# A two-layer image block on eight cores: tail spread ahead of the weighing, norms clamped on GpSimd, one tail tap moved to TensorE

## The chip, the cores and the metric

The kernel runs on the 8 cores of one Trainium2 chip, the same program on each, with one image of the batch per core. The cores don't talk to each other. The time is in device microseconds and is that of the slowest core; lower is better. A core has TensorE (matmuls; PE in the profile, its weight loads PEld), VectorE (DVE), ScalarE (ACT), GpSimd (POOL) and SyncE (SP, which issues the DMAs here). The engines run in parallel and wait for one another through semaphores.

## What is computed

The input is (8, 192, 32, 32) in float32. Two layers follow one another, each as `x = x + layer(group_norm(x))`. The first is a shifted-window attention block with an MLP. The second, in which the change lies, is channel attention with a local branch (H = W = 32, N = 1024, 8 heads of 24 channels):

```python
qkv = dwconv(einsum('bchw,oc->bohw', layernorm(x), w_qkv), w_dw, None, 1)   # 3x3, depthwise
q, k, v = split(qkv, 3, axis=1)                     # each (b, heads, Ch, N) below
qn = q / maximum(norm(q), 1e-12);  kn = k / maximum(norm(k), 1e-12)
attn = relu(einsum('bhcn,bhdn->bhcd', qn, kn) * temperature)
# local pooling: channel quarter i of v is pooled to sz x sz (1, 3, 5, 7) and resized back to 32 x 32
LP = relu(concatenate([resize(Pr @ v[:, quarter] @ Pc) for sz in (1, 3, 5, 7)]))
HP = concatenate([dwconv(v[:, :72], conv3), dwconv(v[:, 72:144], conv5), dwconv(v[:, 144:], conv7)])
out = Ch ** -0.5 * (attn @ v) + qn * HP + LP
out = einsum('bchw,oc->bohw', out, w_proj)
```

## The kernel before

192 channels don't fit 128 partitions, so everything is in a main part (channels 0 to 127) and a tail (the other 64). The tail's work is spread over two halves of the image on partitions 0 to 63 and 64 to 127. An image half has 16 x 32 = 512 pixels, which is one PSUM bank of float32.

Each engine has its program written out by hand, in one function per engine, and runs it strictly in that order. The code near the change, in the second layer, engine by engine:

**VectorE.** It makes the depthwise convolution of q and k tap by tap, then the *tail taps*: the 7x7 filter on the tail of v has 49 taps, of which VectorE makes the first `V_TAPS` (24), GpSimd adds `N_G` (13) that ScalarE multiplied (`products`), and TensorE makes the remaining ones (`T_TAPS`, 12) as matmuls with diagonal weights (`diag_tail`). VectorE's tail taps run in two alternating chains in PSUM (L1541 to L1545), in banks 2 and 0, which the code calls `("sums", 0)` and `("sums", 1)`. Behind tap 13 it multiplies the pooled values (L1599), and behind tap 19 it waits for ScalarE's three sums of squares (`sq_ready`) and clamps them from below (`ssq`, L1602). Then come 8 *inner taps* of the main part (L1574 to L1580, semaphore `taps_i`, again in banks 2 and 0), the sum with TensorE's share and the product with q (L1620, L1622, in `hp_vector`), the attention weights `a` (L1586 to L1596, from the gram matrix), the pooled main part added (L1628), and the tail's own combination into `tails` (L1631 to L1640).

**TensorE.** In this order: `tail_taps()` (diag_tail), the pooling of v, the first inner taps, the edge taps, `gram` (q times k, block by block), `spread_pooled()` (two matmuls that resize the pooled main part, `up_m,pooled`), `weigh_projection()` (the attention weights times the output projection, `late_constants,a`, which waits for all of `a`), `spread_tail()` (the pooled tail resized, two matmuls of 64 columns), and then the output projection's terms: `hp_vector`, `v_padded` with `gt_main` and `gt_tail`, and `tails`. `spread_tail()` writes bank 4, in which the gram matrix was, and so waits for VectorE to have read it.

**GpSimd.** It adds the 16 half-image products of the last q/k tail convolution (L577) and then the 13 tail products (L587). Behind the add number `INV_AFTER` (n == 6, the seventh) it waits for VectorE's clamp and raises the squares to the power -0.5 (`inv`, L591).

**ScalarE.** It makes the products, the squares (`square`, L1131), and the copies out of the banks, and scales the weighed projection into `gt_main`, `gt_tail` and `tail_weights` once the weighing is done.

All matmuls go through one helper, so their line is L596.

Of the kernel before, what the change touches and what calls it, by code (L numbers as in the profile page):

```python
# [16 lines left out]
ALU = mybir.AluOpType  # L17
# [20 lines left out]
LN_EPS, NORM_EPS = 1e-5, 1e-12  # L38
# [4 lines left out]
QR, TC = HR // 2, W + 2  # L43
SR, SC = HR + 6, W + 6

V_TAPS, N_G = 24, 13
NV_INNER = 4
V_LAST1 = (V_TAPS - 2) // 2 * 2 + 1
G_TAPS = list(range(V_TAPS, V_TAPS + N_G))
# [159 lines left out]
def swin_and_channel_attention(nc, x, first_in, wqkv_in_d, w1_in_d, wl_in_d, late_in, wp1_in, pool_in, up_in, chmask_in, y):  # L209
    ctx = ExitStack()  # L210
    with ctx:  # L211
        def sb(name, shape, dt=F32, stack=ctx):
            return stack.enter_context(nc.sbuf_tensor(name, shape, dt))

        def sem(name):
            return ctx.enter_context(nc.semaphore(name))
# [111 lines left out]
        ssq = sb("ssq", [128, 3], F32, l1s)  # L328
# [15 lines left out]
        ps = Banks(banks, [sem(f"bank{i}_full") for i in range(8)], [sem(f"bank{i}_free") for i in range(8)])  # L344
# [6 lines left out]
        ps.add((3,), [("edges",)])  # L351
        ps.add((4,), [("pool",), ("gram",)])
        ps.add((1, 5), [("vt", j) for j in range(4)] + [("qkt", b) for b in range(8)] + [("lp", 0, 0), ("lp", 0, 1)])
        ps.add((4,), [("lp", 1)])
        ps.add((2, 0), [("sums", 0), ("sums", 1)])
        ps.add((3,), [("gt",)])
        ps.add((6, 7, 5), [("y", 0), ("y", 1), ("y", "tail")])

# [27 lines left out]
        var_ready = sem("variances_ready")  # L386
# [11 lines left out]
        taps_i = sem("hp_taps")  # L398
        taps_h = [sem("hp_tail_taps0"), sem("hp_tail_taps1")]
        sq_ready = sem("norms_squared")  # L400
# [92 lines left out]
            sy.wait_ge(y_stored, 16 * n)  # L493

        N_LATE = 5
        INV_AFTER = 6

        @block.gpsimd
        def _(gp):
            chain = Chain(gp, g_chain)  # L500
# [79 lines left out]
            for n in range(len(G_TAPS)):  # L580
                gp.wait_ge(products_ready, n + 1)
                if n == 0:
                    for i in range(2):
                        ps.wait_taken(gp, ("tt", i))
                else:
                    gp.wait_ge(products_added, n)
                gp.tensor_tensor(acc, acc, products[n % RING], ALU.add).then_inc(products_added, 1)  # L587
                if n == INV_AFTER:

                    gp.wait_ge(var_ready, 15)  # L590
                    gp.tensor_tensor(inv[:, :], ssq[:, :], neg_half[:, 0:3], ALU.pow).then_inc(inv_ready, 1)  # L591

        @block.tensor
        def _(pe):
            def mm(dst, lhsT, rhs, start=True, stop=True):
                return pe.matmul(dst, lhsT, rhs, start=start, stop=stop, skip_group_check=True)  # L596
# [292 lines left out]
            def gram(hp):  # L889

                acc = ps.claim(pe, ("gram",))
                pe.wait_ge(taps_q, 18)
                pe.wait_ge(taps_k, 18)
                pe.wait_ge(taps_kq, 16)
                for b in range(9):
                    if b < 8:
                        use = ("qkt", b)
                        bank = ps.claim(pe, use)
                        for i, t in enumerate((K0, KQ, Q0)):
                            flat = img[t][:, 4 * b:4 * b + 4, :].rearrange("p row col -> p (row col)")  # L900
                            last = pe.transpose(bank[:, 128 * i:128 * i + 128], flat, ident)
                        last.then_inc(ps.filled(use), 1)
                    if b in GRAM_INNER:
                        k = INNER_FIRST + GRAM_INNER.index(b)
                        inner_taps(hp, (k,))
                    if b >= 1:
                        n = b - 1
                        ps.wait_taken(pe, ("qkt", n))
                        t = tok[:, n % 2, :]

                        mm(acc[:, 0:D0W], t[:, 256:384], t[:, 0:D0W], start=(n == 0), stop=(n == 7))
                        last = mm(acc[:, C:C + C - D1S], t[:, 128:256], t[:, D1S:C], start=False, stop=(n == 7))
                        last.then_inc(tok_used if n < 7 else ps.filled(("gram",)), 1)

            def weigh_projection():

                bank = ps.claim(pe, ("gt",))
                pe.wait_ge(a_ready, 3)
                mm(bank[:, 0:C], a0[:, 0:C0], wps[:, 0, :], stop=False)
                mm(bank[:, 0:C], a1[:, 0:C0], wps[:, 1, :], start=False)  # L920
                for k, a in enumerate((a0, a1)):
                    for own in (slice(0, 64), slice(64, 128)):
                        last = mm(bank[own, C:2 * C], a[:, C0:C], wps[:, k, :], start=(k == 0), stop=(k == 1))
                last.then_inc(ps.filled(("gt",)), 1)

            def spread_pooled():
                ps.wait_taken(pe, ("pool",))
                for hf in HALVES:
                    use = ("lp", 0, hf)
                    mm(ps.claim(pe, use)[:, :], pooled[:, 0:C0], up_m[:, HT * hf:HT * hf + HT]).then_inc(ps.filled(use), 1)  # L930
            def spread_tail():
                bank = ps.claim(pe, ("lp", 1))
                for hf in HALVES:
                    last = mm(bank[64 * hf:64 * hf + 64, :], pooled[:, C0:C], up_m[:, HT * hf:HT * hf + HT])
                last.then_inc(ps.filled(("lp", 1)), 1)
# [64 lines left out]
            sums = ps.claim(pe, ("edges",))  # L1000
            pe.wait_ge(edges_copied, 64)
            edge_taps(hp, sums)
            gram(hp)
            spread_pooled()
            weigh_projection()
            spread_tail()

            tail_terms = lambda hf: tail_w[:, hf, :], lambda hf: tails[:, hf, :]
            terms = lambda hf: wps[:, 0, :], lambda hf: hpd[:, HR * hf:HR * hf + HR, :]
# [268 lines left out]
        def _(dve):  # L1278
            chain = Chain(dve, v_chain)
# [52 lines left out]
            def lower_weights(what):  # L1332

                _, dst, src, gamma = weights[what]
                for kt in range(2):
                    dve.wait_ge(s_upper, split_at(what) - 1 + kt)
                    dve.scalar_tensor_tensor(dst[:, 2 * kt + 1, :], src[:, kt, :], gamma[:, kt:kt + 1], dst[:, 2 * kt, :].bitcast(F32),
                                             ALU.mult, ALU.subtract).then_inc(s_split, 1)
# [220 lines left out]
            def tail_taps(k0, k1):  # L1559
                for k in range(k0, k1):  # L1560
                    tail_tap(k)
# [36 lines left out]
            tail_taps(0, POOL_AT)  # L1598
            dve.tensor_tensor(pooled[:, :], ps.wait_full(dve, ("pool",))[0:NPOOL, 0:C], chmask[:, :], ALU.mult).then_inc(ps.freed(("pool",)), 1)  # L1599
            tail_taps(POOL_AT, SQUARES_AT)  # L1600
            dve.wait_ge(sq_ready, 3)
            dve.tensor_scalar(ssq[:, :], ssq[:, :], NORM_EPS * NORM_EPS, None, ALU.max).then_inc(var_ready, 1)  # L1602
            tail_taps(SQUARES_AT, V_TAPS)

            for i in range(2):
# [160 lines left out]
```

## Time and profile before

| | before |
|---|---|
| time, median of 3 runs | 187.76 us (187.37 to 189.91) |
| time of the profiled execution | 188.0 us |
| its spans, cores 0 to 7 | 180.2, 180.1, 184.1, 180.8, 181.1, 183.7, 181.0, 186.0 us |
| their mean granted clock | 0.996, 1.000, 0.991, 0.998, 1.000, 0.991, 1.000, 0.972 |
| busy in core 7: PE, DVE, ACT, POOL | 166.5 (90%), 143.6 (77%), 100.7 (54%), 78.7 (42%) us |
| chain that ended last, core 7 | PE bank L596 7%, DVE 4% |

The profile is of the slowest core, 7, unless a row is said to be of another. A span goes from a core's first instruction to its last. The page cuts it into 40 slices of 4.65 us; a digit is the busy share in tenths, and PEclk is the TensorE clock that was granted, in tenths of full speed. Two lines of the page show where the last 15 us differ from the rest:

```profile
PE   0289989999998999999989899899999999959991
PEclk9999999999999999999999999999999999985599
```

### The profile page before, as it was taken

To read this page: it belongs to the slowest core of one execution; us is meant where nothing else is said; L and a number is where in the kernel's file an instruction comes from. 1 tells how busy PE (TensorE), PEld (TensorE's weight loads), DVE (VectorE), ACT (ScalarE), POOL (GpSimd) and SP (SyncE) were. 2 spreads that over 40 slices of the span, in tenths; PEclk is the share of its full clock that TensorE was granted. 3 is DMA by queue.
4 is the path that set the end of the run, shared out by engine and by line. 5 is a ranking of instruction groups with operands and counts; after the bars stand their busy time and mean duration, and the time that the engine had idled before them with its cause. 6 is when DMAs were issued, how large, how long until landed. Compare 5 with 4: busy or idle time off the path is not lost. (4 is left out here: it accounts for less than half of the span.)

```text
span 186.0 us, 3733 instructions; the slowest of 8 cores (180.1 to 186.0 us)
## 1 busy us (share of the span) xinstructions
PE 166.5 (90%) x1392; PEld 119.4 (64%) x1392; DVE 143.6 (77%) x334; ACT 100.7 (54%) x215; POOL 78.7 (42%) x142
## 2 busy tenths in 40 slices
PE   0289989999998999999989899899999999959991
PEld 0275668799887988886877788674676335733230
DVE  0639948499989899697866839999999999994123
ACT  2075384537964967161003865697989948823000
POOL 8111699901603040007004600049999889820000
PEclk9999999999999999999999999999999999985599
DMA  6999200000000000000000000201178000000005
GB/s 148 275 320 299 73 2 4 5 0 4 4 0 4 0 0 4 2 0 0 0 4 0 0 0 0 66 5 28 36 177 173 0 0 4 0 0 0 0 0 169
DMA packets 2627, 8.38 MB, mean 45 GB/s; under 512 B 393, under 2 KB 542, under 8 KB 2610
## 3 DMA queue, kind: packets, MB, share of 16 engines
q1 hardware_dynamic: 2610, 8.15, 16.2%
q8 instruction: 11, 0.18, 0.4%
q14 instruction: 6, 0.05, 0.1%
HBM read 5.17 MB, written 0.79 MB: 32 GB/s over the span
## 5 line engine op out<-in xcount | busy, mean ns | idle before, releaser
L596 PE MATMUL bank<-first_constants 128*128 128x128 f32 x94 | 14.0, 301 | 8.1 <-DMA first_constants<-in_first 8.1
L526 POOL TENSOR_TENSOR rs<-ve,neg_half 128x2 f32<-128x2 f32 x12 | 8.5, 706 | 23.7 <-DVE ve L1318 23.2
L577 POOL TENSOR_TENSOR image<-image,h 128x512 f32<-128x512 f32 x8 | 10.8, 1366 | 17.8 <-ACT h L1189 17.8
L596 PEld LDWEIGHTS bank<-first_constants 128*128 128x128 f32 x94 | 12.7, 211 | 8.7 <-DMA first_constants<-in_first 8.1
L1545 DVE SCALAR_TENSOR_TENSOR bank<-vt_padded,first_constants,bank 128x512 f32<-128x512 f32 x21 | 14.1, 746 | 0.0
L1107 ACT ACTIVATE hid<-bank,bias 128x512 f32<-128x512 f32 x12 | 8.1, 685 | 8.3 <-PE bank L596 8.1
L1523 DVE SCALAR_TENSOR_TENSOR image<-raw,first_constants,image 128x512 f32<-128x512 f32 x16 | 11.8, 809 | 0.1
L577 POOL TENSOR_TENSOR image<-image,hp 128x512 f32<-128x512 f32 x8 | 10.0, 1266 | 0.0
L587 POOL TENSOR_TENSOR hp_tail<-hp_tail,h 128x512 f32<-128x512 f32 x7 | 9.5, 1353 | 0.9
L596 PE MATMUL bank<-both,w1s 128*128 128x512 f32 x24 | 9.3, 390 | 0.0
L1027 ACT ACTIVATE h<-X,gnb,grs 128x512 f32<-128x512 f32 x2 | 1.5, 808 | 14.5 <-POOL gnb L519 14.5
L1523 DVE SCALAR_TENSOR_TENSOR bank<-raw,first_constants,bank 128x512 f32<-128x512 f32 x14 | 9.3, 751 | 0.0
L1437 DVE TENSOR_TENSOR hid_lower<-hid,hid_upper 128x512 fp32r<-128x512 f32 x12 | 8.3, 692 | 0.4
L517 POOL TENSOR_TENSOR grs<-gve,neg_half 128x2 f32<-128x2 f32 x2 | 1.4, 706 | 16.0 <-DVE gve L1309 16.0
L587 POOL TENSOR_TENSOR hp_tail<-hp_tail,hp 128x512 f32<-128x512 f32 x6 | 7.7, 1276 | 1.1 <-ACT hp L1221 0.6
L596 PE MATMUL bank<-raw_v,diag_v 64*64 64x512 f32 x36 | 7.9, 588 | 0.0
L596 PE MATMUL bank<-raw_v_swapped,diag_v 64*64 64x512 f32 x36 | 7.9, 588 | 0.0
L1401 DVE TENSOR_REDUCE mx<-bank 128x8 f32<-128x512 f32 x8 | 5.5, 685 | 3.1 <-PE bank L596 3.0
L596 PE MATMUL bank<-nc_tail,wls 128*128 128x512 f32 x20 | 7.8, 390 | 0.0
L596 PE MATMUL bank<-up,w1s 128*128 128x512 f32 x24 | 7.5, 395 | 0.0
L561 POOL MEMSET raw_vt_quarters<- 128x680 f32 x1 | 0.7, 671 | 15.9 <-DVE hid_upper L1435 15.9
L1645 DVE TENSOR_TENSOR X<-bank,X 64x512 f32<-64x512 f32 x2 | 1.4, 688 | 7.6 <-PE bank L596 7.6
(277 smaller groups left out, 530.9 us busy)
## 6 DMA issues: line engine op xcount, KB each, us to landing
late_constants<-in_late SPq DMA_DIRECT2D x1, 996.0 KB
w_in<-in_w SPq DMA_DIRECT2D x1, 768.0 KB, 10.5
wqkv_in<-in_wqkv SPq DMA_DIRECT2D x1, 704.0 KB, 8.4
wl_in<-in_wl SPq DMA_DIRECT2D x1, 640.0 KB, 12.2
v_edges<-v_padded SPq DMA_DIRECT2D x2, 315.0 KB, 5.6
v_edges<-v_padded SPq DMA_DIRECT2D x2, 288.0 KB, 4.6
X<-in_x SPq DMA_DIRECT2D x1, 512.0 KB, 5.2
out_y<-X SPq DMA_DIRECT2D x2, 256.0 KB, 2.5
```

Source lines behind the costliest of these rows:

```text
L517: chain.done(gp.tensor_tensor(grs[:, :], gve[:, :], neg_half[:, 0:2], ALU.pow))
L526: chain.done(gp.tensor_tensor(rs[:, h, own], ve[:, h, own], neg_half[:, own], ALU.pow))
L577: gp.tensor_tensor(dst, dst, image(products[n % RING]), ALU.add).then_inc(taps_kq, 1)
L587: gp.tensor_tensor(acc, acc, products[n % RING], ALU.add).then_inc(products_added, 1)
L596: return pe.matmul(dst, lhsT, rhs, start=start, stop=stop, skip_group_check=True)
L1027: return act.activation(dst, src, ACT.Identity, bias=shift, scale=scale)
L1107: act.activation(hid[:, n % GELU_RING, :], ps.wait_full(act, step)[:, :], ACT.Gelu, bias=bias[:, 4 + m:5 + m]).then_inc(ps.freed(step), 1)
L1401: chain.done(dve.tensor_reduce(mx[:, h, r, :], bank, AX_X, ALU.max))
L1437: dve.tensor_tensor(hidl[:, h, m, :], own, hidu[:, h, m, :].bitcast(F32), ALU.subtract).then_inc(hidl_ready, 1)
L1523: op = dve.scalar_tensor_tensor(dst, pix, vec[:, col:col + 1], acc, ALU.mult, ALU.add)
L1545: op = dve.scalar_tensor_tensor(dst, pix, w, acc, ALU.mult, ALU.add)
L1645: dve.tensor_tensor(pix, ps.wait_full(dve, ("y", "tail"))[64 * hf:64 * hf + 64, :], pix, ALU.add).then_inc(y_ready, 1)
```

## The change

Four things are changed. (1) `V_TAPS` is 23 instead of 24, so VectorE makes one tail tap less; the 13 taps of ScalarE and GpSimd move on by one, and TensorE has 13 instead of 12, with one more diagonal matrix made by GpSimd early in the first layer. (2) The clamp of the squares is GpSimd's, just ahead of its power, and both stand behind its fifth add instead of its seventh; GpSimd waits for ScalarE's squares itself. (3) `spread_tail()` stands ahead of `weigh_projection()` and writes bank 2, the one of `("sums", 0)`, instead of bank 4. (4) Since VectorE's inner taps use bank 2, TensorE waits ahead of it for all 8 of them (`taps_i`).

```diff
-V_TAPS, N_G = 24, 13
+V_TAPS, N_G = 23, 13
...
-        ps.add((4,), [("lp", 1)])
         ps.add((2, 0), [("sums", 0), ("sums", 1)])
+        ps.place[("lp", 1)] = ps.place[("sums", 0)]
...
-        INV_AFTER = 6
+        INV_AFTER = 4
...
                 if n == INV_AFTER:
 
-                    gp.wait_ge(var_ready, 15)
+                    gp.wait_ge(sq_ready, 3)
+                    chain.done(gp.tensor_scalar(ssq[:, :], ssq[:, :], NORM_EPS * NORM_EPS, None, ALU.max))
+                    chain.wait()
                     gp.tensor_tensor(inv[:, :], ssq[:, :], neg_half[:, 0:3], ALU.pow).then_inc(inv_ready, 1)
...
             gram(hp)
             spread_pooled()
+            pe.wait_ge(taps_i, 2 * NV_INNER)
+            spread_tail()
             weigh_projection()
-            spread_tail()
...
             tail_taps(POOL_AT, SQUARES_AT)
-            dve.wait_ge(sq_ready, 3)
-            dve.tensor_scalar(ssq[:, :], ssq[:, :], NORM_EPS * NORM_EPS, None, ALU.max).then_inc(var_ready, 1)
             tail_taps(SQUARES_AT, V_TAPS)
```

The rows below are the engines' instructions in the order in which they stand in the program, with a count where equal ones follow one another; line numbers behind the edits are higher by two or three in the changed kernel.

TensorE behind the gram matrix, in the kernel before (`up_m,pooled` 128 wide is the first spread, 64 wide the tail's, `late_constants,a` the weighing):

```order
L596 MATMUL bank<-up_m,pooled 128x512 x2
L596 MATMUL bank<-late_constants,a 128x192 x2
L596 MATMUL bank<-late_constants,a 64x192 x4
L596 MATMUL bank<-up_m,pooled 64x512 x2
L596 MATMUL bank<-hp_vector,late_constants 128x512 x2
```

and in the changed one:

```order
L598 MATMUL bank<-up_m,pooled 128x512 x2
L598 MATMUL bank<-up_m,pooled 64x512 x2
L598 MATMUL bank<-late_constants,a 128x192 x2
L598 MATMUL bank<-late_constants,a 64x192 x4
L598 MATMUL bank<-hp_vector,late_constants 128x512 x2
```

The tail's two matmuls have moved from behind the weighing to ahead of it.

VectorE from the pooled values to the inner taps, in the kernel before (`ssq` is the clamp):

```order
L1599 TENSOR_TENSOR pooled<-bank,chmask 84x192
L1545 SCALAR_TENSOR_TENSOR bank<-vt_padded,first_constants,bank 128x512 x6
L1602 TENSOR_SCALAR ssq<-ssq 128x3
L1545 SCALAR_TENSOR_TENSOR bank<-vt_padded,first_constants,bank 128x512 x4
L1545 SCALAR_TENSOR_TENSOR hp_tail<-vt_padded,first_constants,bank 128x512
L1607 TENSOR_TENSOR hp_tail<-bank,hp_tail 128x512
```

and in the changed one:

```order
L1602 TENSOR_TENSOR pooled<-bank,chmask 84x192
L1548 SCALAR_TENSOR_TENSOR bank<-vt_padded,first_constants,bank 128x512 x8
L1548 SCALAR_TENSOR_TENSOR hp_tail<-vt_padded,first_constants,bank 128x512
L1548 SCALAR_TENSOR_TENSOR bank<-vt_padded,first_constants,bank 128x512
L1608 TENSOR_TENSOR hp_tail<-bank,hp_tail 128x512
```

The clamp is gone and ten taps are left where eleven stood.

GpSimd in its tail adds, in the kernel before:

```order
L587 TENSOR_TENSOR hp_tail<-hp_tail,h 128x512 x2
L587 TENSOR_TENSOR hp_tail<-hp_tail,hp 128x512
L591 TENSOR_TENSOR inv<-ssq,neg_half 128x3
L587 TENSOR_TENSOR hp_tail<-hp_tail,hp 128x512
L587 TENSOR_TENSOR hp_tail<-hp_tail,h 128x512 x2
```

and in the changed one:

```order
L587 TENSOR_TENSOR hp_tail<-hp_tail,h 128x512
L591 TENSOR_SCALAR ssq<-ssq 128x3
L593 TENSOR_TENSOR inv<-ssq,neg_half 128x3
L587 TENSOR_TENSOR hp_tail<-hp_tail,h 128x512
L587 TENSOR_TENSOR hp_tail<-hp_tail,hp 128x512 x2
```

The clamp is new here, and both it and the power stand two adds earlier.

## Rows read from the trace of the kernel before

**Rows 1.** The cores: span, mean granted TensorE clock.

```profile
core 0: 180.2 us, clock 0.996
...
core 2: 184.1 us, clock 0.991
...
core 5: 183.7 us, clock 0.991
...
core 7: 186.0 us, clock 0.972
```

**Rows 2.** Timeline, TensorE, core 7: start, us, engine, line, instruction, idle before it.

```profile
162.32 1.93 PE L596 MATMUL bank<-up_m,pooled 84*128 84x512 f32 x4
166.31 3.10 PE L596 MATMUL bank<-late_constants,a 128*128 128x192 f32 x12 [2.06 <-DVE a L1596]
169.19 1.92 PE L596 MATMUL bank<-up_m,pooled 84*64 84x512 f32 x4
171.04 5.30 PE L596 MATMUL bank<-hp_vector,late_constants 128*128 128x512 f32 x8
```

**Rows 3.** Timeline, TensorE, core 0, the same stretch.

```profile
162.22 1.93 PE L596 MATMUL bank<-up_m,pooled 84*128 84x512 f32 x4
165.07 1.69 PE L596 MATMUL bank<-late_constants,a 128*128 128x192 f32 x12 [0.92 <-DVE a L1596]
166.59 1.03 PE L596 MATMUL bank<-up_m,pooled 84*64 84x512 f32 x4
167.55 2.99 PE L596 MATMUL bank<-hp_vector,late_constants 128*128 128x512 f32 x8
...
173.35 2.94 PE L596 MATMUL bank<-tails,tail_weights 128*64 128x512 f32 x8
```

**Rows 4.** Windows, core 7: busy PE, PEld, DVE, ACT, POOL; clock, DMA, GB/s.

```profile
170.00:173.00 3.00, 3.00 (x7) 0.93 (x4) 1.38 (x2) 1.11 (x4) 0.00 (x0) 0.50 0.00 0
```

**Rows 5.** Timeline, TensorE: three rows of core 2, then one of core 4.

```profile
163.58 1.93 PE L596 MATMUL bank<-up_m,pooled 84*128 84x512 f32 x4
167.57 3.10 PE L596 MATMUL bank<-late_constants,a 128*128 128x192 f32 x12 [2.07 <-DVE a L1596]
...
171.55 2.99 PE L596 MATMUL bank<-hp_vector,late_constants 128*128 128x512 f32 x8
...
166.02 1.69 PE L596 MATMUL bank<-late_constants,a 128*128 128x192 f32 x12 [2.06 <-DVE a L1596]
```

**Rows 6.** Timeline, VectorE: two rows of core 7, then one of core 0.

```profile
150.09 1.27 DVE L1602 TENSOR_SCALAR ssq<-ssq 128x3 f32<-128x3 f32 x1
151.28 2.72 DVE L1545 SCALAR_TENSOR_TENSOR bank<-vt_padded,first_constants,bank 128x512 f32<-128x512 f32 x4
...
149.99 0.15 DVE L1602 TENSOR_SCALAR ssq<-ssq 128x3 f32<-128x3 f32 x1
```

**Rows 7.** Timeline, TensorE, core 7: first tail tap; first instruction behind them.

```profile
132.03 0.38 PE L596 MATMUL bank<-vt_padded,diag_tail 64*64 64x256 f32 x1
...
137.44 0.33 PE L880 MATMUL bank<-first_constants,hp_vector 128*128 128x128 f32 x1
```

**Rows 8.** Timeline, GpSimd, core 7.

```profile
12.90 0.19 POOL L519 TENSOR_TENSOR gnb<-gnm,grs 128x2 f32<-128x2 f32 x1
...
150.06 2.70 POOL L587 TENSOR_TENSOR hp_tail<-hp_tail,h 128x512 f32<-128x512 f32 x2
...
154.31 0.86 POOL L591 TENSOR_TENSOR inv<-ssq,neg_half 128x3 f32<-128x3 f32 x1
...
162.51 1.53 POOL L587 TENSOR_TENSOR hp_tail<-hp_tail,h 128x512 f32<-128x512 f32 x1
```

**Rows 9.** Timeline, VectorE, core 7, behind the inner taps.

```profile
161.01 0.69 DVE L1620 TENSOR_TENSOR hp_vector<-bank,hp_vector 128x512 f32<-128x512 f32 x1
...
165.70 0.23 DVE L1594 TENSOR_SCALAR a<-a 128x144 f32<-128x144 f32 x1
...
167.40 0.68 DVE L1631 TENSOR_TENSOR hp_tail<-hp_tail 128x512 f32<-128x512 f32 x1
```

## The prediction, made before the result was known

> **What bounds the kernel now.** I read five views in this order.
>
> *The cores.* The time is that of the slowest core. In the profiled execution core 7 has a span of 186.0 us, core 2 184.1, while core 0 needs 180.2 for the same program [rows 1]. So the first question is what 6 us separates core 7 from core 0.
>
> *The chain that ended last and TensorE's timeline at the end of core 7.* From the spreading of the pooled values on, TensorE runs in one line to the end. It starts `up_m,pooled` at 162.32, then sits idle 2.06 us until VectorE has the attention weights `a` (L1596), weighs the projection at 166.31, and only then spreads the pooled tail (169.19), although its input is that of the first spread [rows 2]. The same groups in core 0 [rows 3]: idle 0.92 us, weighing 1.69 us instead of 3.10, tail spread 1.03 instead of 1.92, the `hp_vector` terms 2.99 instead of 5.30.
>
> *The windows of core 7.* Between 170 and 173 TensorE is busy throughout at a granted clock of 0.50 [rows 4]: 1.2 GHz instead of 2.4. What the engine did before was to idle for 2.06 us. Core 2 shows the same wait (2.07) and a slow weighing (3.10), but its `hp_vector` terms start 3.98 us later and run at full speed again, so there the fall was short; core 5 is like it. Core 4 idled 2.06 too and kept the clock (weighing 1.69), and core 6 with it [rows 5]. A gap near 2.1 us is thus a draw in which a core loses nothing, about 1.5 us (3.98 against core 0's 2.48), or about 4.6 (4.73 against 2.48, and 5.30 against 2.99). The gap of 0.92 us cost core 0 nothing; cores 1 and 3 idle as long and keep the clock too.
>
> *VectorE's timeline.* Why is the gap 0.92 in one core and 2.06 in another? The clamp of the three squared norms (L1602, 128x3) took 0.15 us in core 0 and 1.27 us in core 7 [rows 6]; its next tap starts 1.19 us after its start. A pair of GpSimd adds starts at 150.06, the clamp at 150.09, and it lasts about as long as the first of them [rows 6, 8]. VectorE is never idle from there to the attention weights, so the 1.1 us arrive whole at TensorE's wait.
>
> So two things set the end: VectorE's row of work up to `a`, and TensorE's clock behind the wait for it.
>
> **The change part by part.**
>
> *One tail tap from VectorE to TensorE.* VectorE's four taps from 151.28 take 2.72 us and follow one another every 0.66 us [rows 6]: `a` is ready 0.66 us earlier. TensorE's 12 taps take from 132.03 to 137.44, 0.45 us each [rows 7]; a thirteenth delays everything behind it by 0.45 us. ScalarE, which copies their bank, and GpSimd, which adds ScalarE's products, shift with it. The one more diagonal that GpSimd makes is a small multiply early in the first layer, ahead of its long wait for TensorE's last projection there: nothing.
>
> *The clamp to GpSimd.* VectorE loses 1.19 us in cores 2, 4, 5, 6, 7 and 0.1 in cores 0, 1, 3. On GpSimd the nearest row is a 128x2 multiply of 0.19 us; the upper bound is the present 1.27, a whole operation of the other engine waited for [rows 6, 8]. I take 0.2, since nothing in the 128x2 row says that it waits. Either is hidden: `inv` was ready at 155.17 and comes about two adds earlier now, while VectorE first needs it at 161.01 - 1.85 = 159.2 [rows 8, 9]. The squares are what the present clamp waits for, and VectorE isn't idle ahead of it at 150.09, so they are there for GpSimd's fifth add too, and the new wait costs nothing. GpSimd's adds all shift by 0.45 with ScalarE, and the clamp's 0.2 comes on top, less the 0.3 us that GpSimd waits for a product now: the last add would run from about 162.9 to 164.4 instead of 162.51 to 164.04. VectorE takes its result at L1631, at 167.40 - 1.85 = 165.5 [rows 9]. With 1.27 us for the clamp the two would meet, and behind that TensorE asks for `tails` last of all.
>
> *The tail spread ahead of the weighing, in bank 2.* It no longer needs the bank of the gram matrix, so it needn't wait for `a`. Its new wait (all eight inner taps of VectorE) is met before L1620 starts, at 159.2, and TensorE gets there at 164.6. Its 0.96 us at full clock (start to start, core 0) fills the gap.
>
> *Sum.* `a` is ready for TensorE in core 7 at 166.31 - 0.66 - 1.19 = 164.46; in core 0 at 165.07 - 0.66 - 0.1 = 164.3. TensorE gets to the weighing at the start of the first spread + 0.45 + 1.86 (1.93 less the 0.07 by which groups overlap) + 0.96: core 7 165.59, core 0 165.49, core 2 166.85. So **TensorE doesn't wait for VectorE any more**, with about 1.1 us to spare, and there is no gap behind which the clock could fall. Weighing to `hp_vector` terms is then 2.48 - 0.96 = 1.52 us. Span by core:
> core 0: (165.49 - 165.07) - 0.96 = -0.54, so 179.7.
> core 7: (165.59 - 166.31) - (171.04 - 166.31 - 1.52) - (5.30 - 2.99) = -0.72 - 3.21 - 2.31 = -6.24, so 179.8.
> core 2: -0.72 - (171.55 - 167.57 - 1.52) = -0.72 - 2.46 = -3.18, so 180.9.
> Core 5 (183.7) loses 3.1 like core 2 and comes to 180.6; cores 4 and 6, with the gap but without the fall, lose 0.72 + 0.96 = 1.7; cores 1 and 3 are like core 0. All stay below core 2.
> Core 2 is now the slowest, because it came to the first spread at 163.58 and core 0 at 162.22, a lag from earlier in the program that the change leaves. The slowest span falls from 186.0 to 180.9. This execution's time was 188.0, 2.0 above its span, and it stands 0.2 above the median of the runs shown (187.76). So **188.0 - 5.1 = 182.9 us**, 2.6% under the median.
>
> *A rule that speaks against it.* GpSimd's last add would run from about 162.9 to 164.4, and VectorE's clamp of `a` (L1594, 128x144, now 0.23 us at 165.70, behind GpSimd's end [rows 8, 9]) comes at 165.70 - 1.85 = 163.85, inside it. If it has to wait as the clamp at 150.09 did, it costs 0.5 us, and `a` is ready at 165.0 in core 7, still ahead of 165.59. The Trainium skill, "SBUF — State Buffer", section "Who interferes with whom", says that such a single-input vector instruction in SBUF and a GpSimd instruction share one pair of ports under an exclusive lock, and that who starts second blocks fully; the 1.27 us of [rows 6] agrees. By that rule the wait of 0.5 us would come, where the 0.23 us of the row has none; the slack covers it.
>
> **The rivals.**
>
> *The clock still falls, briefly (10%).* For it: the fall in cores 2, 5 and 7 is a draw, and something less than a gap may do. Against: the three cores with 0.92 us of idling have 1.00 throughout. A short fall costs core 2 what it cost before, 1.4 to 1.5 us: 184.4.
>
> *The gap stays (9%).* VectorE could meet GpSimd twice, at L1594 and at L1596, each for a whole add of 1.3 to 1.5 us, so that `a` is ready at 164.46 + 2.8 = 167.3 (two waits of 1.4) in core 7 against 165.59. That is a gap of 1.7, the draw is on again, and a long fall (4.6 us) returns in some core: 182.9 + 1.7 up to 188, no change. Against: the two follow one another in 0.27 us, and GpSimd has one add left there. That the change doesn't do what it says comes to the same: if a gap of 2 us had another cause than `a`, the long fall stays and the time is 187 to 188.
>
> *Slower (5%).* The new order puts more narrow work (the tail spread, 64 columns wide, then the weighing) in one row. If the clock fell at it and stayed down to the end, the groups from the tail spread on, which take core 0 from 166.59 to 176.29 plus 1.52 for the weighing = 11.2 us, would take near 21.6 (core 7 shows 2.9, 1.85 and 5.2 at half clock for the first three, and twice the full-clock time is the bound for the rest). That is 10.4 us more, 193.3 in core 2. It is slower by over 2% only if over 8.6 us of that is paid. Core 7's fall, the longest here, paid 4.6, and core 0 did the same work with 1.00 throughout.
>
> **How the numbers follow.** The forecast has 76%: 181.8 to 184.0. The low end is the sum without core 2's lag (1.3 us, if no core starts so late: 181.6, rounded up since some core will lag a little); the high end adds a microsecond for what I hid. The range must leave out no more than 2 in 10, so it reaches over the short fall: 181.8 to 185.5. Two per cent is about what a measurement of this kernel can tell from no change: under 184.0 is faster, over 191.5 slower. Faster is the forecast less its upper edge, 75%; same is both falls, 20%; slower 5%.
>
> **What would show it.** Right: TensorE starts the weighing within 0.1 us of the tail spread's end in every core, with no idle time put down to `a`; the weighing takes 1.69 us and the `hp_vector` terms 2.99 in all eight cores; mean clocks are at 0.99 or above; 13 taps on TensorE take 5.9 us; `inv` is ready near 153 to 154; the slowest core is simply the one that was late at the first spread. Wrong: an idle stretch before the weighing, a clock of 0.50 in any core's last 20 us, L1594 (now renumbered by 3) at over 1 us, or a first spread that starts more than 0.45 us later than before against the core's own earlier stages.

## The result, and the profile after

| | before | after |
|---|---|---|
| time, median of 4 runs | 187.89 us (187.37 to 189.91) | 182.94 us (182.35 to 183.05) |
| ratio | | 0.974, 95% interval 0.970 to 0.977 |
| profiled execution | 188.0 us | 183.05 us |
| spans, cores 0 to 7 | see the table of before | 179.5, 179.7, 180.8, 180.8, 180.9, 179.7, 181.0, 180.7 us |
| lowest clock of a core | 0.972 | 0.995 |

The kernel is 2.6% faster; 182.9 us was forecast. An execution in which the cores of one die are longer at a lower clock would usually be set aside as slow, but the kernel before has such falls of its own (17 of its 18 executions with the long fall below would go), so every execution is counted here, and without them the ratio of the changed kernel is 0.981 and 0.988 in the two groups below where it ran again. The slowest core is now 6. The views of it that answer to those of before follow, beginning with the cores ([rows 1]).

```profile
core 0: 179.5 us, clock 0.995
...
core 2: 180.8 us, clock 1.000
...
core 5: 179.7 us, clock 0.998
core 6: 181.0 us, clock 1.000
core 7: 180.7 us, clock 0.999
```

Core 7 was 5.8 us slower than core 0; now all eight lie within 1.5 us. The page's slices of TensorE and its clock no longer end in 5599:

```profile
PE   0097989999999899999998989989999999999991
PEclk9999999999999999999999999999999999999999
```

TensorE's timeline in core 6, behind the gram matrix ([rows 2, 3]), then a window of it (columns as in [rows 4]):

```profile
163.92 2.94 PE L598 MATMUL bank<-up_m,pooled 84*128 84x512 f32 x8
166.79 1.72 PE L598 MATMUL bank<-late_constants,a 128*128 128x192 f32 x12
168.44 2.99 PE L598 MATMUL bank<-hp_vector,late_constants 128*128 128x512 f32 x8
171.36 2.02 PE L598 MATMUL bank<-v_padded,gt_main 128*128 128x512 f32 x4
173.32 1.10 PE L598 MATMUL bank<-v_padded,gt_tail 128*64 128x512 f32 x4
174.25 2.94 PE L598 MATMUL bank<-tails,tail_weights 128*64 128x512 f32 x8
```

```profile
170.00:173.00 3.00, 3.00 (x9) 0.87 (x8) 0.66 (x1) 0.25 (x2) 0.00 (x0) 1.00 0.00 0
```

Both spreads are one group of 8 matmuls now, the weighing follows without an idle time in brackets, and the clock of the window is 1.00 where it was 0.50. All eight cores read like this. The tail taps in core 6 ([rows 7]): 13 x 0.451 = 5.86 us.

```profile
133.20 0.38 PE L598 MATMUL bank<-vt_padded,diag_tail 64*64 64x256 f32 x1
...
139.06 0.33 PE L882 MATMUL bank<-first_constants,hp_vector 128*128 128x128 f32 x1
```

VectorE in core 6 ([rows 6, 9]): the second inner tap, the first product with q, the two clamps of `a`, and what comes behind them.

```profile
155.46 0.75 DVE L1581 SCALAR_TENSOR_TENSOR bank<-v_padded,first_constants,edge_sums 128x512 f32<-128x512 f32 x1
...
160.97 1.17 DVE L1623 SCALAR_TENSOR_TENSOR hp_vector<-hp_vector,inv,image 128x512 f32<-128x512 f32 x1
...
164.93 0.23 DVE L1597 TENSOR_SCALAR a<-a 128x144 f32<-128x144 f32 x1
165.19 1.22 DVE L1599 TENSOR_SCALAR a<-a 64x72 f32<-64x72 f32 x1
166.45 1.29 DVE L1629 SCALAR_TENSOR_TENSOR hp_vector<-bank,hp_vector 128x512 f32<-128x512 f32 x2
```

GpSimd in core 6 ([rows 8]):

```profile
152.91 0.22 POOL L591 TENSOR_SCALAR ssq<-ssq 128x3 f32<-128x3 f32 x1
153.22 0.88 POOL L593 TENSOR_TENSOR inv<-ssq,neg_half 128x3 f32<-128x3 f32 x1
154.07 1.28 POOL L587 TENSOR_TENSOR hp_tail<-hp_tail,h 128x512 f32<-128x512 f32 x1
155.49 3.25 POOL L587 TENSOR_TENSOR hp_tail<-hp_tail,hp 128x512 f32<-128x512 f32 x2
158.89 2.70 POOL L587 TENSOR_TENSOR hp_tail<-hp_tail,h 128x512 f32<-128x512 f32 x2
161.74 3.21 POOL L587 TENSOR_TENSOR hp_tail<-hp_tail,hp 128x512 f32<-128x512 f32 x2
165.09 1.27 POOL L587 TENSOR_TENSOR hp_tail<-hp_tail,h 128x512 f32<-128x512 f32 x1
```

These two lists hold what was not forecast. L1599 takes 1.22 us instead of 0.20, in all eight cores. It starts 0.10 us behind GpSimd's last add (165.09) and ends at 166.41, 0.05 behind the end of that add. So `a` is ready 2.49 us behind the start of the first spread, and TensorE comes to the weighing 2.87 behind it. From the end of the last clamp to a waiting weighing it takes 0.14 us (the clamp of the first run below ends at 164.60 and its weighing starts at 164.74), so **0.24 us is to spare**.

### The profile page after: what moved, and what is told of

It is laid out like the page before. It is cut to its first block, busy times and chain, and to the rows that moved or that the text cites. A ratio compares the mean times of both kernels' runs of the same rounds, so it can differ in the third digit from the quotient of the medians.

```text
span 181.0 us, 3750 instructions; the slowest of 8 cores (179.5 to 181.0 us)
## 1 busy us (share of the span) xinstructions
PE 163.1 (90%) x1400; PEld 118.6 (66%) x1400; DVE 142.8 (79%) x332; ACT 100.9 (56%) x215; POOL 79.7 (44%) x144
## 4 chain that ended last, share of the span: by engine, by line
PE 75%; DVE 12%; DMA 4%; ACT 3%; issue 2%; POOL 1%; SPq 1%; DVEq 0%; ACTq 0%; POOLq 0%
PE bank L598 65%; DMA first_constants<-in_first 4%; DVE image L1526 3%; PE bank L678 2%; PE bank L758 2%; PE bank L665 2%; PE bank L903 2%; PE bank L668 1%; ACT nrm L1030 1%; DVE X L1646 1%; DVE bst L1427 1%; DVE on L1417 1%; DVE bst L1327 1%; DVE X L1449 1%; DVE gtok L1424 1%
## 5 line engine op out<-in xcount | busy, mean ns | idle before, releaser
L1548 DVE SCALAR_TENSOR_TENSOR bank<-vt_padded,first_constants,bank 128x512 f32<-128x512 f32 x20 | 13.4, 748 | 0.0
L587 POOL TENSOR_TENSOR hp_tail<-hp_tail,h 128x512 f32<-128x512 f32 x7 | 8.9, 1276 | 0.7
L587 POOL TENSOR_TENSOR hp_tail<-hp_tail,hp 128x512 f32<-128x512 f32 x6 | 8.7, 1456 | 1.0 <-ACT hp L1224 0.3
L1292 DVE BATCH_NORM_STATS2 gst_n<-X 128x6 f32<-128x512 f32 (+1 forms) x4 | 2.6, 682 | 6.5 <-DMA X<-in_x 6.5
```

The costliest lines, as they stand in the source:

```text
L1548: op = dve.scalar_tensor_tensor(dst, pix, w, acc, ALU.mult, ALU.add)
```

## The experiments

Twelve runs, of ten other kernels and twice of the changed one, were made in three groups, each with the kernel before beside it. The change works by taking away falls of the clock, and those are drawn anew in each execution, so it helps to see first how the kernel before comes out. Sorted by the lowest mean clock of its eight cores, its 31 executions beside the experiments are:

```
lowest clock of a core   executions   time
0.995 or more             2           183.90 and 184.52 us
0.991                    11           184.75 to 186.68 us
0.973                    18           188.29 to 189.50 us
```

The profiled execution, with 0.972 in core 7 and 0.991 in cores 2 and 5 [rows 1], ties these clocks to the long and the short fall of the prediction. Of the 248 cores 187 had no fall, 38 the short and 23 the long one: the time is the worst of eight draws. The changed kernel ran 14 times and no core was below 0.995. (A mean of 0.994 to 0.999 needn't be a fall that costs: in core 0 of the changed kernel, at 0.995, the clock is 1.00 up to 177 us and 0.50 from 178 on, and TensorE's last matmul ends at 175.3.) The medians of the kernel before are 187.89 us above and 186.33, 188.63 and 188.44 us in the groups. They differ by what each group drew: the first had the long fall in 2 of 7 executions, the others in 16 of 24. So kernels of one group are best compared with each other.

**The clamp alone.** The kernel before, with the clamp and the power on GpSimd behind the fifth add.

```diff
-        INV_AFTER = 6
+        INV_AFTER = 4
-                    gp.wait_ge(var_ready, 15)
+                    gp.wait_ge(sq_ready, 3)
+                    chain.done(gp.tensor_scalar(ssq[:, :], ssq[:, :], NORM_EPS * NORM_EPS, None, ALU.max))
+                    chain.wait()
-            dve.wait_ge(sq_ready, 3)
-            dve.tensor_scalar(ssq[:, :], ssq[:, :], NORM_EPS * NORM_EPS, None, ALU.max).then_inc(var_ready, 1)
```

> The kernel before with the clamp of the squares on GpSimd behind its fifth add, and nothing else. Theory (the gap behind the first spread is what lets the clock fall, and the clamp's wait behind a GpSimd add makes it long): VectorE's 1.19 us go in the stalled cores, the gap is 0.85 to 1.2 us in all eight, no core's granted clock falls in the last 20 us, time 183.4 to 184.0, so most of the whole change's 5 us comes from this part alone. Rival (the clock falls by other causes, or only a closed gap keeps it): some core still shows a weighing of 3.1 us, time 186 to 188.

183.18 us (183.05 to 183.75) against 186.33. TensorE in core 7:

```profile
162.19 1.93 PE L598 MATMUL bank<-up_m,pooled 84*128 84x512 f32 x4
164.74 1.69 PE L598 MATMUL bank<-late_constants,a 128*128 128x192 f32 x12 [0.62 <-DVE a L1598]
```

The gap is 0.62 to 0.84 us, and no core lost its clock. The clamp takes 0.23 us on GpSimd, and those of `a` 0.23 and 0.20: nothing meets here. Gap and time are both a little under what was expected, 0.85 to 1.2 and 183.4 to 184.0. One part alone gives 3.15 us and ends within 0.3 us of the changed kernel's medians in the other groups (182.89 to 183.48).

**The tap alone.** `V_TAPS` 23 in the kernel before.

```diff
-V_TAPS, N_G = 24, 13
+V_TAPS, N_G = 23, 13
```

> The kernel before with one tail tap moved from VectorE to TensorE, and nothing else. Theory: the clamp may still wait for a GpSimd add (1.2 us in the cores that lose the draw), but the gap is shorter by 0.66 + 0.45 us: 0.95 in those cores and none in the others, so no fall of the clock; time 183.4 to 184.2. Rival: 186 to 188, with a weighing of 3.1 us in some core. If no core's clamp waits any more, the moment has moved off the add, and the time is 182.8 to 183.2.

183.80 us (183.34 to 185.37) against 186.33. VectorE in core 7, the squares' clamp and the two of `a`:

```profile
150.14 0.30 DVE L1602 TENSOR_SCALAR ssq<-ssq 128x3 f32<-128x3 f32 x1
...
163.75 0.24 DVE L1594 TENSOR_SCALAR a<-a 128x144 f32<-128x144 f32 x1
164.01 1.21 DVE L1596 TENSOR_SCALAR a<-a 64x72 f32<-64x72 f32 x1
```

The 1.27 us of the clamp has gone without anybody moving the clamp, and 1.21 has appeared at L1596, in all cores. A tap less shifts VectorE against GpSimd, and so changes which instruction meets an add. The gap is 0.63 to 0.65 us and the weighing takes 1.69. The time fits the first of the expected cases, but by another stall: with the squares' clamp off the add, 182.8 to 183.2 had been expected.

**The spread alone.** The two edits of bank and order in the kernel before.

```diff
-        ps.add((4,), [("lp", 1)])
+        ps.place[("lp", 1)] = ps.place[("sums", 0)]
-            weigh_projection()
+            pe.wait_ge(taps_i, 2 * NV_INNER)
             spread_tail()
+            weigh_projection()
```

> The kernel before with the tail's spread ahead of the weighing in bank 2, and nothing else. Theory: it fills 0.96 us of the gap; in the cores whose clamp waited 1.2 us an idle stretch of 1.1 us is left, which is near the 0.92 us that no core paid for before, so no fall of the clock and 183.5 to 184.2 us. Rival: 1.1 us are enough for a short fall in some core: 184.5 to 186; or the falls have nothing to do with the gap: 187 to 188.

183.33 us (183.22 to 184.17) against 186.33. TensorE in core 7:

```profile
162.22 2.94 PE L596 MATMUL bank<-up_m,pooled 84*128 84x512 f32 x8
166.21 1.69 PE L596 MATMUL bank<-late_constants,a 128*128 128x192 f32 x12 [1.05 <-DVE a L1597]
```

The gap of 2.06 is down to 1.04 to 1.07 us in the six cores whose clamp still takes 1.27, and there is none in cores 0 and 2, where it takes 0.15. A gap of 1.07 costs no clock, and the time is 0.2 us below the expected range. Each part alone is thus enough against the falls, and the gains of 3.2, 2.5 and 3.0 don't add up.

**The gap filled.** Here nothing is earlier: in the kernel before, TensorE does idle work while it waits for `a`.

```diff
+                for _ in range(8):
+                    mm(bank[:, 0:128], ident, ident)
                 pe.wait_ge(a_ready, 3)
```

> The kernel before with eight 128-column matmuls of the identity into the weighing's bank, which the weighing overwrites, ahead of the wait for the attention weights. It does the same useful work at the same moments, and TensorE is kept at work in the gap. Theory: the attention weights are as late as before in the stalled cores, but no core's clock falls; weighing 1.69 us everywhere; time 184.3 to 184.8 (the span of a stalled core that kept its clock, 181.1, with the latest core's lag of 1.4 and 2.0 us around it). So the clock's share of the 5 us is about 3.3 and the gap's about 1.7. Rival (falls come whatever TensorE does there): 187 to 188.

184.54 us (183.84 to 184.72) against 186.33. Core 5, whose squares' clamp takes 1.27 us:

```profile
163.29 1.93 PE L596 MATMUL bank<-up_m,pooled 84*128 84x512 f32 x4
165.05 1.95 PE L596 MATMUL bank<-first_constants 128*128 128x128 f32 x16
167.21 1.72 PE L596 MATMUL bank<-late_constants,a 128*128 128x192 f32 x12 [0.20 <-DVE a L1598]
```

The wait for `a` is as long as before (the weighing starts 3.92 us behind the first spread, and 3.99 in [rows 2]), but the engine idles for only 0.20 of it, and no core has a fall: not the three of this execution with the long wait (1, 5 and 6), and none of the 32 cores in the four executions. In the five other cores the idle matmuls outlast the wait, and the weighing starts 3.55 us behind the first spread, where core 0 had 2.85 [rows 3], so a part of the 184.54 may be theirs. It comes out where the kernel before comes out in its two executions without a fall, 183.9 and 184.5. So the expected 5 us are two things: 1 to 1.6 us of waiting (184.54 against the 182.9 to 183.5 of the changed kernel), and 3.4 to 4.1 of clock (up to the 187.9 to 188.6 of the kernel before), which the mere presence of work in the gap brings back. Both bounds are of other groups; against the luckier kernel before of its own group (186.33) the filling brings 1.8.

**`a` made late in the changed kernel.** The reverse: four and a half adds of VectorE, whose result nothing reads, stand ahead of `a`.

```diff
+                for _ in range(4):
+                    chain.done(dve.tensor_tensor(hpt[1][:, :, :], image(ps.bank(("sums", 1))[:, :]), hpt[1][:, :, :], ALU.add))
+                    chain.wait()
...
                 dve.scalar_tensor_tensor(a0[:, 0:D0W], acc[:, 0:D0W], rq[:, 0:1], mask0[:, 0:D0W], ALU.mult, ALU.mult).then_inc(a_ready, 1)
```

> The changed kernel with four and a half idle additions (128x512, into a buffer that nothing reads) on VectorE ahead of the attention weights, so that these come later by 3.3 us; the 1.0 us for which VectorE now waits behind GpSimd's last add goes, so the gap ahead of the weighing is near 2.1 us in all eight cores, as it was before, with the three edits all in place. Theory (the gap lets the clock fall): about half of the cores show a weighing of 3.1 us, and the time is 186.5 to 189.5: 182.9 + 2.1 for the gap and 1.4 to 3.7 for a fall. Rival (the old order of the two groups was what cost the clock, not the gap): no fall, 185.0.

186.61 us (186.15 to 188.55), 3.1 above the changed kernel beside it (183.48). TensorE in cores 4, then 0, then 5:

```profile
168.78 1.69 PE L598 MATMUL bank<-late_constants,a 128*128 128x192 f32 x12 [2.04 <-DVE a L1604]
170.40 2.99 PE L598 MATMUL bank<-hp_vector,late_constants 128*128 128x512 f32 x8
...
168.39 1.71 PE L598 MATMUL bank<-late_constants,a 128*128 128x192 f32 x12 [2.04 <-DVE a L1604]
170.03 4.62 PE L598 MATMUL bank<-hp_vector,late_constants 128*128 128x512 f32 x8
...
169.28 3.10 PE L598 MATMUL bank<-late_constants,a 128*128 128x192 f32 x12 [3.15 <-DVE a L1604]
172.31 4.59 PE L598 MATMUL bank<-hp_vector,late_constants 128*128 128x512 f32 x8
```

The same gap of 2.04 us leaves core 4 at full clock and takes core 0's behind the weighing. The falls are back, in 6 of 8 cores of this execution and 63 of 88 in the eleven, behind a gap and in the new order. Their size isn't the expected one: only core 5 shows a weighing of 3.1 us, and from the weighing's start to the end of the `hp_vector` terms five cores lose 1.6 us and core 5 3.0; none loses 4.6. So the time is at the low end of the forecast. Core 5 has 1.1 us more, and VectorE and GpSimd say why. Core 4 (first two rows), core 5 (last two):

```profile
155.34 0.75 DVE L1581 SCALAR_TENSOR_TENSOR bank<-v_padded,first_constants,edge_sums 128x512 f32<-128x512 f32 x1
...
155.39 3.25 POOL L587 TENSOR_TENSOR hp_tail<-hp_tail,hp 128x512 f32<-128x512 f32 x2
...
154.74 1.85 DVE L1581 SCALAR_TENSOR_TENSOR bank<-v_padded,first_constants,edge_sums 128x512 f32<-128x512 f32 x1
...
154.75 2.97 POOL L587 TENSOR_TENSOR hp_tail<-hp_tail,hp 128x512 f32<-128x512 f32 x2
```

The inner tap that reads `v_padded` and `edge_sums` starts 0.05 us ahead of GpSimd's pair of adds in core 4, and GpSimd pays: 3.25 us instead of 2.70. In core 5 they start within 0.01 us of one another, and VectorE pays: 1.85 instead of 0.75.

**The clamp back on VectorE.** The changed kernel without its part (2), the first diff read backwards.

> The changed kernel with the clamp given back to VectorE behind its 19th tap, and GpSimd's power back behind its seventh add; the tap and the spread stay moved. With the tap moved alone, the clamp took 0.3 us in all cores. Theory: the weights of the attention are then ready no later than TensorE needs them, no gap, and the time is that of the changed kernel, 182.5 to 183.3: the clamp's part, worth 3 us alone, is worth nothing behind the other two. Rival (each part adds its own): the clamp waits 1.2 us again, a gap of 0.5 to 1 us opens, 183.5 to 184.2.

183.78 us (183.47 to 184.03) against 183.48 (183.07 to 183.62). The squares' clamp takes 0.29 to 0.30 us, the second clamp of `a` 1.21, and there is no gap. The time is 0.5 us above the forecast and in the range of the rival, but what the rival gave as its cause, a clamp of 1.2 us and a gap, isn't there. Behind the other two parts, the clamp's move is worth some 0.3 us, with ranges that overlap, where it was worth 3.15 alone.

**The weights clamped in PSUM.** In the changed kernel, the scaling and the clamp of `a` are done within the gram matrix's bank, and the mask is multiplied in last, so that no instruction of `a` reads and writes SBUF only.

```diff
-                dve.scalar_tensor_tensor(a0[:, 0:D0W], acc[:, 0:D0W], rq[:, 0:1], mask0[:, 0:D0W], ALU.mult, ALU.mult).then_inc(a_ready, 1)
+                first = chain.done(dve.tensor_scalar(acc[:, 0:D0W], acc[:, 0:D0W], rq[:, 0:1], 0.0, ALU.mult, ALU.max))
...
-                dve.tensor_scalar(a0[:, 0:D0W], a0[:, 0:D0W], 0.0, None, ALU.max).then_inc(a_ready, 1)
+                dve.tensor_tensor(a0[:, 0:D0W], acc[:, 0:D0W], mask0[:, 0:D0W], ALU.mult).then_inc(a_ready, 1)
```

> The changed kernel with the attention weights made in two steps with one SBUF operand each: scaled and clamped at zero in the gram matrix's own PSUM bank, then multiplied by the mask into SBUF. Theory (the second clamp of the weights waits for GpSimd's last add, because both of its operands are in SBUF): the instruction of 1.22 us is gone, the weights are ready 0.9 to 1.0 us earlier, and since TensorE doesn't wait for them the time stays that of the changed kernel within 0.3 us. Rival (any VectorE instruction that meets that add waits): an instruction of 1.2 us stays, at another line. Second rival (VectorE still bounds the end): 182.0.

183.03 us (182.68 to 183.46) against 183.48 (183.07 to 183.62). VectorE in core 4:

```profile
155.20 1.77 DVE L1581 SCALAR_TENSOR_TENSOR bank<-v_padded,first_constants,edge_sums 128x512 f32<-128x512 f32 x1
...
165.73 0.31 DVE L1597 TENSOR_TENSOR a<-bank,late_constants 128x144 f32<-128x144 f32 x1
166.07 0.23 DVE L1599 TENSOR_TENSOR a<-bank,late_constants 64x72 f32<-64x72 f32 x1
```

The 1.22 us is gone from `a`, as expected, but `a` isn't earlier: it is ready 2.75 us behind the first spread (at 166.30; 163.55 is the spread's start), where the changed kernel has 2.49. The microsecond now stands at L1581, 1.77 for 0.75, 0.06 us behind the start of GpSimd's pair (155.14), in all eight cores. So the run doesn't show what `a` would be without a meeting; it shows the meeting at another place, for the same price, and the 0.45 us between the two medians can't be put down to `a`, since TensorE waits for it in neither. The trace with 15 products, below, shows what is missing here.

**The changed kernel again**, beside the three above.

> The changed kernel once more, on the chip of the other runs of this group, as the measure for them: 182.6 to 183.1.

183.48 us (183.07 to 183.62), 0.4 above the expected; L1581 0.75 and `a` ready at 2.49 to 2.53 us behind the first spread, as before.

**One tap from TensorE to GpSimd.** If TensorE is in one line to the end, taking a tail tap from it must pay. The kernel with the weights in PSUM, with 14 products of ScalarE and GpSimd, 12 taps of TensorE.

```diff
-V_TAPS, N_G = 23, 13
+V_TAPS, N_G = 23, 14
```

> The changed kernel with the attention weights built in PSUM as in the run before (scaled and clamped in the bank of the gram matrix, then multiplied by the mask into `a`), and one of TensorE's 13 tail taps moved on to ScalarE and GpSimd (14 products). Theory: behind the change TensorE is the bound in one line, and a tail tap costs it 0.451 us; GpSimd and ScalarE have room. Then the first spread starts 0.45 us earlier against TensorE's own earlier stages, the weighing still waits for nothing or for at most 0.3 us, since the weights are now read from PSUM and no longer meet GpSimd's last add: 0.3 to 0.45 us below the changed kernel run beside it. GpSimd's last add ends 1.0 to 1.6 us later, which VectorE's sum of the tail takes at most 1.5 us later than now, and `tails` is wanted last of all. Rival: GpSimd's later add holds the tail's sum so long that `tails` is late at the end, +0.5 us or more. Rival: ScalarE's products, not TensorE, set the time, no difference.

**182.50 us** (181.95 to 182.78) against 182.89 for the changed kernel beside it (182.58 to 183.28): 0.39 less, for a tap of 0.45. This is the fastest kernel here. It differs from the changed kernel in two things, so the medians don't part them, but the trace does. First tail tap and first spread, in core 7, are 30.27 us apart:

```profile
133.30 0.38 PE L598 MATMUL bank<-vt_padded,diag_tail 64*64 64x256 f32 x1
...
163.57 2.94 PE L598 MATMUL bank<-up_m,pooled 84*128 84x512 f32 x8
166.45 1.71 PE L598 MATMUL bank<-late_constants,a 128*128 128x192 f32 x12
```

In the changed kernel it is 30.72 (163.92 - 133.20), and 30.71 with the weights in PSUM and 13 products: on TensorE the 0.45 us are the tap's. L1581 takes 1.30 us here, and the weighing waits for nothing.

**Two taps from TensorE to GpSimd**, with the weights in PSUM (first text) and without (second).

```diff
-V_TAPS, N_G = 23, 13
+V_TAPS, N_G = 23, 15
```

> As the run before it, with 15 products on ScalarE and GpSimd and 11 tail taps on TensorE. Theory: 0.9 us earlier at the first spread; the weights `a`, which had 0.3 us to spare, are then 0.5 us late, so a gap of about 0.5 us stands ahead of the weighing, short enough for the clock to stay; no better than the run with 14 products by more than 0.2 us. GpSimd's last add ends near 169.5, and `tails` is ready near 173, a microsecond ahead of its use. Rival: GpSimd's two more adds (2.7 to 3.2 us) reach the end and cost 0.5 to 1.5 us.

> The changed kernel with 15 products instead of 13 and 11 tail taps on TensorE, attention weights as in the changed kernel. Theory: TensorE is 0.9 us earlier at the first spread, `a` is ready no earlier than now, so the weighing waits 0.6 us; clamps of `a` still meet a GpSimd add, the two together now perhaps both: a gap of 0.6 to 1.1 us, the clock stays at 1.00 since gaps up to 1.07 us kept it; time 0 to 0.3 us below the changed kernel. Rival: the stall comes to both clamps (up to 1.3 us more), a gap over 1.9 us, the clock falls in some cores, and the time is 1.5 us or more above the changed kernel.

183.12 us (182.65 to 184.13) and 183.12 (182.82 to 183.42): a tap more is worse than one, and no better than none, with the weights in PSUM or without. But not by a wait for `a`, as I had written: the weighing waits for nothing in the first and for at most 0.16 us in the second. TensorE in core 7 of the first of the two:

```profile
144.67 7.15 PE L598 MATMUL bank<-v_edges,diag_edges 128*64 128x512 f32 x32 [0.55 <-DMA v_edges<-v_padded]
...
162.41 0.69 PE L598 MATMUL bank<-qk_tokens 128*128 128x144 f32 x4 [0.30 <-ACT qk_tokens L1033]
```

TensorE, 0.9 us earlier, is at its edge taps before their DMA has landed, and at the gram matrix's last block before ScalarE has copied it. From the first tail tap (132.13) to the first spread (162.94) it takes 30.81 us, 0.54 more than with 14 products where 0.45 less was due; these two waits, neither of which stands in core 7 of that run, are 0.85 of the 0.99. The next limit on TensorE lies there, not at `a`. The same trace shows what was missing above, VectorE with next to no meeting. Core 7:

```profile
154.51 0.86 DVE L1581 SCALAR_TENSOR_TENSOR bank<-v_padded,first_constants,edge_sums 128x512 f32<-128x512 f32 x1
...
164.47 0.23 DVE L1599 TENSOR_TENSOR a<-bank,late_constants 64x72 f32<-64x72 f32 x1
```

From the start of L1581 to the end of L1599 it takes 10.19 us, where the weights in PSUM with 13 products take 11.10 (155.20 to 166.30) and the changed kernel 10.95 (155.46 to 166.41). The form in PSUM does make `a` earlier, by 0.8 us, once the microsecond isn't paid at L1581.

**The changed kernel a third time**, for these three.

> The changed kernel itself, beside the three runs before it on one chip, so that tenths of a microsecond can be compared: 182.4 to 183.5 us.

182.89 us (182.58 to 183.28).

## Why the prediction came out as it did

- **The clock is most of the gain: right.** The gap filled (184.54, no falls, same wait) and `a` made late (186.61, falls back) show it from both sides. The prediction gave core 7 6.24 us, of which 3.21 + 2.31 - 0.96 = 4.56 for the clock; the executions of before with and without the long fall lie about 4 to 5 us apart.
- **TensorE doesn't wait for `a`: right, with the spare mis-sized.** The step that failed is "with about 1.1 us to spare": 0.24 us was, 0.9 less. It failed at the meeting with GpSimd, which costs 1.02 (1.22 for 0.20). The prediction named that risk and priced it at 0.5 us at the first clamp, L1594: that one (now L1597) takes 0.23 in every core, and the one behind it (L1599) 1.22. The last add was forecast at 162.9, 0.13 us behind the first spread of 162.77 that the same sum gives; it starts 1.17 behind it. The clamp's 0.31 (start to start) and the 0.33 us of waiting that it replaced cancel, as forecast. Ten adds, though, from 148.82 to 165.09 without clamp and power, take 15.1 us where the ten of before from 147.22 to 162.51, without the power and that wait, took 14.1.
- **What slows the adds** was left out of the sum: GpSimd pays too, when it starts second. This is read from what overlaps, and no run took one of these meetings away by itself. The pair at 155.49 meets L1581, begun at 155.46, and takes 3.25 us; that at 161.74 lies over the end of L1623 (160.97 to 162.14) and over the next one (from 162.78), and takes 3.21; the pair between them has no such partner and takes 2.70.
- **The rule of the Trainium skill** ("SBUF — State Buffer", section "Who interferes with whom") was weighed only against VectorE. The same section says that a VectorE instruction with two SBUF inputs meets GpSimd's reads as well, and that the order of issue decides who blocks. The rows agree: L1581 reads `v_padded` and `edge_sums`, L1623 `hp_vector` and `image`, and GpSimd's 3.25 turns into VectorE's 1.85 when the order turns round.
- **The parts' prices: right, but for one.** 13 taps took 5.86 us (5.9 forecast), tap to first spread grew from 30.29 in core 7 to 30.72 in core 6 (+0.43; 0.45), the clamp took 0.22 (0.2), `inv` was ready at 154.1 (153 to 154), the first spread and the weighing start 2.87 apart (2.82). The weighing and the `hp_vector` terms start 1.65 apart, and the sum had 1.52.
- **The span of each core: only its slowest.** "Core 2 is now the slowest" missed by name. Forecast and measured: core 0 179.7 and 179.5, core 2 180.9 and 180.8, but core 5 180.6 and 179.7, core 6 179.3 and 181.0, core 7 179.8 and 180.7. Core 6 came to its first tail tap at 131.62 before and at 133.20 after, ahead of everything that the change touches. The lag is drawn anew in each execution; some core has it, which is what the sum needed. That 182.9 met 182.94 so closely is in part luck: the slowest core came to its first spread at 163.92, where the sum has 163.58 + 0.45 = 164.03, and that 0.11 us offset most of the 0.18 by which two terms were low (2.82 for 2.87, and 1.52 for 1.65).
- **The rivals.** A short fall without a gap: in no core of the changed kernel's 14 executions. The gap stays, because VectorE meets GpSimd twice: it met it once. No profile of the twelve has it meet both at L1581 and at the clamps of `a` for a whole add; but the 9% stood on a spare of 1.1 us and was low for the 0.24 there was. A meeting more in core 5 of the run with `a` late cost 1.1 us and led to 188.55. Slower, by the clock in narrow work: not seen, the tail spread and the weighing ran at 1.00.

Open: what decides whether a core keeps its clock behind the same gap of 2.03 to 2.07 us, and why the falls are of other sizes in the changed kernel with `a` late.

## What to carry to other kernels

Before counting a stall's microseconds, look at the granted clock behind it, in every core: here 2 us of idling on TensorE cost up to 4.6 more, and on eight cores the worst draw is the time, so shortening the gap to 1 us by any one part brought nearly the whole gain, and filling it with idle work most of it. Where VectorE and GpSimd work in SBUF side by side, price a shift of one against the other by whole instructions and for both, and expect that a stall that is removed can reappear at the next pair that start close together. Once TensorE is in one line to the end, its own work is what counts (0.39 us for a tap of 0.45), until the transfers and copies that it used to trail come into view.

## What the runs showed of the hardware that was not expected

- The draw is only in long gaps: idling of 2.03 to 2.07 us on TensorE was followed by a clock of 0.50 in some cores (3 of 5 before, 5 of 7 with `a` late) and 1.00 in others, in both orders of work; idling of 0.2 to 1.07 us, in the kernel before and in the first four runs, was followed by 1.00 in every core profiled.
- In the kernel before the falls come in two sizes, at mean clocks of 0.991 and 0.973 (1.5 and 4.6 us), and its time in three steps, near 184, 186 and 189 us. With `a` late in the changed kernel they cost 1.6 and 3.0 us.
- Two instructions that start 0.01 to 0.1 us apart decide a microsecond: the squares' clamp took 0.15 us where it started 0.02 behind GpSimd's add (149.97, core 0), and 1.27 us where it started 0.03 behind (150.06, core 7) [rows 6, 8]. The 128x1 multiplies of `rq` (L1589, 0.20 us at 163.75, within GpSimd's pair from 161.74) took 0.20 or 0.21 in every core profiled.
